# The gate of 16-expert slots on VectorE in pairs out of PSUM, between the operations of a sort

**Profile.** The page is one execution under the profiler, slowest core; times in us unless marked ns, Lnnn a source line. Parts: engine busy times, 40 slices in busy tenths (PEclk is TensorE's granted clock), DMA queues, the critical chain, the costliest instruction groups (busy, mean ns, idle before and its releaser), DMA issues. The chain is left out here.

```text
span 3452.8 us, 47594 instructions
## 1 busy us (share of the span) xinstructions
PE 2487.0 (72%) x13594; PEld 1226.2 (36%) x13596; DVE 2347.2 (68%) x4122; ACT 1741.7 (50%) x3385; POOL 1505.5 (44%) x1171
## 2 busy tenths in 40 slices
PE   5999898999999466536666256778887186756748
PEld 1222222222222123335555135556665044533312
DVE  4887868878788278879998387666665155633367
ACT  2887877878788356524444233334545142223410
POOL 1211211212110015569999652246674567877400
PEclk9999999999999667669999566767777598878968
DMA  8355253351641112236666301111111121111225
GB/s 256 104 162 144 63 166 80 112 169 38 169 112 52 68 52 85 88 106 195 194 194 194 97 21 24 33 32 33 33 15 28 29 56 35 35 29 45 55 80 225
DMA packets 255898, 319.99 MB, mean 93 GB/s; under 512 B 71788, under 2 KB 191916, under 8 KB 255160
## 3 DMA queue, kind: packets, MB, share of 16 engines
q1 hardware_dynamic: 230072, 297.20, 28.6%
q0 software_dynamic: 25600, 20.17, 3.2%
HBM read 170.26 MB, written 147.00 MB: 92 GB/s over the span
## 5 line engine op out<-in xcount | busy, mean ns | idle before, releaser
L2200 DVE TENSOR_TENSOR arena<-banks,arena 128x512 f32<-128x512 f32 x512 | 317.5, 682 | 95.7 <-PE banks L1091 76.8
L978 POOL TENSOR_TENSOR arena<-arena 128x256 f32<-128x256 f32 x144 | 355.6, 2502 | 27.5 <-ACT arena L1872 27.4
L2200 DVE TENSOR_TENSOR keys<-banks,arena 128x512 f32<-128x512 f32 x512 | 317.6, 682 | 65.1 <-PE banks L1091 43.6
L1750 ACT ACTIVATE arena<-arena 128x512 f32<-128x512 f32 x512 | 287.9, 619 | 137.4 <-DVE arena L2200 88.5
L1038 POOL DMA_INDIRECT arena<-src_dram,edges_now x272 | 301.2, 1107 | 94.7 <-issue 76.2
L1091 PE MATMUL banks<-arena 96*128 96x512 bf16 x1024 | 291.2, 400 | 50.1 <-DVE arena L2200 39.4
L1750 ACT ACTIVATE keys<-keys 128x512 f32<-128x512 f32 x512 | 280.7, 616 | 46.8 <-PE banks L1114 39.8
L1929 ACT ACTIVATE arena<-arena,mx 128x128 f32<-128x128 f32 x256 | 99.6, 391 | 330.6 <-DVE mx L2533 330.5
L909 POOL TENSOR_TENSOR work<-work,keys 128x512 f32<-128x512 f32 x32 | 41.0, 1280 | 509.6 <-ACT keys L1686 509.6
L1013 POOL DMA_INDIRECT arena<-dst_dram,arena x192 | 202.2, 1053 | 66.3 <-issue 65.7
L1573 PE MATMUL banks<-arena 128*128 128x160 bf16 x1740 | 158.1, 247 | 93.3 <-DVE arena L2731 92.9
(11 more groups left out here) (420 smaller groups left out, 5598.9 us busy)
## 6 DMA issues: line engine op xcount, KB each, us to landing
sorted_dram<-zeros SPq DMA_DIRECT2D x8, 8192.0 KB, 27.9
arena<-in_w SPq DMA_DIRECT2D x150, 384.0 KB, 3.8
arena<-parts_dram SPq DMA_DIRECT2D x192, 128.0 KB, 4.6
experts_dram<-keys SPq DMA_DIRECT2D x64, 256.0 KB, 2.0
keys<-experts_dram SPq DMA_DIRECT2D x8, 2048.0 KB, 8.4
parts_dram<-nodes SPq DMA_DIRECT2D x16, 768.0 KB, 3.3
slot_out_dram<-zeros SPq DMA_DIRECT2D x8, 1280.0 KB, 30.5
arena<-sorted_dram SPq DMA_DIRECT2D x150, 64.0 KB, 2.9
```

The costliest lines, as they stand in the source:

```text
L978: pool.tensor_tensor(slot_hid[:, j % RING], slot_silu[:, j % RING], slot_up[:, j % RING], ALU.mult)\
L1750: act.activation(a_slots[r % 2][:, j, :], p_slots[r % 2][:, j, :], ACT.Abs).then_inc(absolute, 1)
L2200: dve.tensor_tensor(p_slots[r % 2][:, j, :], banks[:, j, :], table[:, PER_GROUP * g + j, at:at + HALF], ALU.mult).then_inc(masked, 1)
```

**Old kernel.**

| | us |
|---|---|
| time, median of 3 | 3448.29 |
| lowest and highest | 3433.68, 3452.85 |
| the profiled execution: its own time, and its span | 3454.72, 3452.8 |
| TensorE busy (matmul) | 2487.0 (72%) |
| VectorE busy | 2347.2 (68%) |
| ScalarE busy | 1741.7 (50%) |
| GpSimd busy | 1505.5 (44%) |

**Reference program.**

```python
def _L2_ffn_ref(x, gate_w, gate_b, w1, w2, w3):      # 16 experts, hidden 256
    logits = jnp.einsum('bsd,de->bse', x, gate_w) + gate_b
    probs = jax.nn.softmax(logits, axis=-1)
    top_probs, top_idx = jax.lax.top_k(probs, 2)
    ...
    h1 = jnp.einsum('bsd,edh->bseh', x, w1)
    h2 = jnp.einsum('bsd,edh->bseh', x, w2)
    hidden = jax.nn.silu(h1) * h2                    # the gate
    expert_out = jnp.einsum('bseh,eho->bseo', hidden, w3)
    return jnp.einsum('bseo,bse->bso', expert_out, dispatch)

def _L3_ffn_ref(x, ..., edge_index):                 # graph attention over 524288 edges
    ...
    e_max = jax.ops.segment_max(e, dst, num_segments=M)
    denom = jax.ops.segment_sum(ee, dst, num_segments=M)
    agg = jax.ops.segment_sum(msg, dst, num_segments=M)
...
t = t + _L2_ffn_ref(_ln_t(t), ...)
t = t + _L3_attn_ref(_ln_t(t), ...)                  # windowed attention: the third loop
t = t + _L3_ffn_ref(_ln_t(t), ...)
```

**Patch.** VectorE makes the gate now, for two slots in one operation of 128x512: it reads the Silu halves from SBUF and the other halves straight from PSUM, so ScalarE's copy (L1872) and GpSimd's multiply (L978) go. Four PSUM banks hold the hidden halves in place of two. Behind each of the 72 pairs VectorE issues one operation of the sort, half a stage; TensorE's and ScalarE's waits count pairs. Ten stages (20 operations) follow behind the last pair, and 32 stages stand in the first two turns of the third loop, two for each step. The loops run a constant 18 groups, and the operations that made the number of groups go.

```diff
-SORT_HEAD = 62
+SORT_IN_SLOTS, SORT_BEHIND = 36, 10
+SORT_HEAD = SORT_IN_SLOTS + SORT_BEHIND
 EVEN, EVEN_RUN, EVEN_BLOCK = 320, 2, 64
 EVEN_TURN = 2
...
-        slot_silu, slot_up, slot_hid = (L2[name].rearrange("p (s n) -> p s n", s=RING)
-                                        for name in ("slot_silu", "slot_up", "slot_hid"))
+        slot_silu, slot_hid = (L2[name].rearrange("p (s n) -> p s n", s=RING) for name in ("slot_silu", "slot_hid"))
+        UP_BANKS = (2, 3, 6, 7)
...
-            pool.wait_ge(slots_known, 1)
-            groups = pool.value_load(groups_int[0:1, 0:1], min_val=0, max_val=SLOT_GROUPS)
-            with pool.Fori(0, SLOT_GROUPS) as c:
-                with pool.If(c < groups):
-                    for j in range(SLOT_GROUP):
-                        pool.wait_ge(slot_up_copied, c * SLOT_GROUP + (j + 3))
-                        pool.wait_ge(slot_mm, c * SLOT_GROUP + (j + 1))
-                        pool.tensor_tensor(slot_hid[:, j % RING], slot_silu[:, j % RING], slot_up[:, j % RING], ALU.mult)\
-                            .then_inc(slot_hid_ready, 1)
...
             def up(j, at):
                 pe.wait_ge(slot_xt, at + 1)
                 pe.wait_ge(slot_staged[j], c * 16 + (16 if j < AHEAD_SLOTS else 32))
-                pe.wait_ge(slot_up_copied, at + 1)
+                pe.wait_ge(slot_hid_ready, c * (SLOT_GROUP // 2) + (j // 2 + 1))
                 for n in range(2 * CHUNKS):
-                    last = pe.matmul(banks[:, 2 + j % 2, n * P:(n + 1) * P], staged[:, j, n * P:(n + 1) * P],
+                    last = pe.matmul(banks[:, UP_BANKS[j % RING], n * P:(n + 1) * P], staged[:, j, n * P:(n + 1) * P],
                                      xgt[:, j % RING, :], start=True, stop=True)
                 last.then_inc(slot_h, 1)
 
-            def down(j, at):
-                pe.wait_ge(slot_hid_ready, at + 5)
+            def down(j, at, pair):
+                pe.wait_ge(slot_hid_ready, pair + 3)
                 pe.wait_ge(slot_y_ready, at + 3)
...
-                        turn(n)
-                        down((j - BEHIND) % SLOT_GROUP, at - BEHIND)
+                for j in range(SLOT_GROUP):
+                    at = c * SLOT_GROUP + j
+                    up(j, at)
+                    n = (j + 2) % SLOT_GROUP
+                    pe.wait_ge(slot_loaded[n], c * 16 + (32 if n < 2 or n >= AHEAD_SLOTS else 16))
+                    turn(n)
+                    down((j - BEHIND) % SLOT_GROUP, at - BEHIND, c * (SLOT_GROUP // 2) + (j // 2 - BEHIND // 2))
             for n in range(SLOT_GROUP - BEHIND, SLOT_GROUP):
-                down(n, groups * SLOT_GROUP - (SLOT_GROUP - n))
+                down(n, SLOT_GROUPS * SLOT_GROUP - (SLOT_GROUP - n), (SLOT_GROUPS * SLOT_GROUP - BEHIND) // 2)
...
-                with act.If(c < groups):
-                    for j in range(SLOT_GROUP):
-                        at = c * SLOT_GROUP + j
-                        act.wait_ge(slot_h, at + 1)
-                        act.wait_ge(slot_hid_ready, at + 1)
-                        act.activation(slot_silu[:, j % RING], banks[:, 2 + j % 2, 0:HIDDEN], ACT.Silu)
-                        act.activation(slot_up[:, j % RING], banks[:, 2 + j % 2, HIDDEN:2 * HIDDEN], ACT.Copy)\
-                            .then_inc(slot_up_copied, 1)
-                        turned((j + 2) % SLOT_GROUP, at + 2)
-                        output(j, at - BEHIND, c)
+                for j in range(SLOT_GROUP):
+                    at = c * SLOT_GROUP + j
+                    act.wait_ge(slot_h, at + 1)
+                    act.wait_ge(slot_hid_ready, c * (SLOT_GROUP // 2) + (j // 2 + 1))
+                    act.activation(slot_silu[:, j % RING], banks[:, UP_BANKS[j % RING], 0:HIDDEN], ACT.Silu)\
+                        .then_inc(slot_silu_ready, 1)
+                    turned((j + 2) % SLOT_GROUP, at + 2)
+                    output(j, at - BEHIND, c)
             for j in range(BEHIND):
-                output(j, groups * SLOT_GROUP - (BEHIND - j), groups)
+                output(j, SLOT_GROUPS * SLOT_GROUP - (BEHIND - j), SLOT_GROUPS)
...
-            for n, (signal, amount) in enumerate(((slot_y_ready, 2), (slot_mm, 2), (slot_hid_ready, 4),
-                                                   (slot_up_copied, 2), (slot_out[0], 16), (slot_out[1], 32),
+            for n, (signal, amount) in enumerate(((slot_y_ready, 2), (slot_mm, 2), (slot_hid_ready, 2),
+                                                   (slot_silu_ready, 2), (slot_out[0], 16), (slot_out[1], 32),
...
-            go(dve.tensor_copy(slot_at, slot_start))
-            go(dve.tensor_copy(groups_int[:], ends[:, EXPERTS - 1:EXPERTS]))
-            go(dve.tensor_scalar(groups_int[:], groups_int[:], SLOT_GROUP - 1, None, ALU.add))
-            dve.tensor_scalar(groups_int[:], groups_int[:], SLOT_GROUP.bit_length() - 1, None, ALU.logical_shift_right)\
-                .then_inc(slots_known, 1)
+            dve.tensor_copy(slot_at, slot_start).then_inc(slots_known, 1)
...
             stages = [(phase, dist_log) for phase in range(1, COLS.bit_length()) for dist_log in range(phase - 1, -1, -1)]
-            assert len(stages) % 2 == 0 and SORT_HEAD + 2 * BLOCKS == len(stages)
-
-            def sort_stage(n):
-
-                if n:
+            assert len(stages) % 2 == 0 and SORT_HEAD + 4 * BLOCKS == len(stages)
+
+            def sort_half(step):
+
+                n, half = divmod(step, 2)
+                if n and half == 0:
                     dve.wait_ge(sort_step, 2 * n)
                 near, far, low, high = compared(keys[n % 2], keys[(n + 1) % 2], *stages[n])
-                dve.tensor_tensor(low, near, far, ALU.min).then_inc(sort_step, 1)
-                dve.tensor_tensor(high, near, far, ALU.max).then_inc(sort_step, 1)
-
-            for n in range(SORT_HEAD):
-                sort_stage(n)
+                if half == 0:
+                    dve.tensor_tensor(low, near, far, ALU.min).then_inc(sort_step, 1)
+                else:
+                    dve.tensor_tensor(high, near, far, ALU.max).then_inc(sort_step, 1)
+
+            def gate_pair(pair):
+
+                dve.wait_ge(slot_silu_ready, 2 * pair + 4)
+                dve.wait_ge(slot_mm, 2 * pair + 2)
+                at = 2 * pair % RING
+                dve.tensor_tensor(slot_hid[:, at:at + 2, :], slot_silu[:, at:at + 2, :],
+                                  banks[:, UP_BANKS[at]:UP_BANKS[at] + 2, HIDDEN:2 * HIDDEN], ALU.mult).then_inc(slot_hid_ready, 1)
+
+            N_PAIRS = SLOT_GROUPS * SLOT_GROUP // 2
+
+            for pair in range(N_PAIRS):
+                gate_pair(pair)
+                sort_half(pair)
+            for n in range(N_PAIRS, 2 * SORT_HEAD):
+                sort_half(n)
...
                     if stage is not None:
-                        sort_stage(stage + k)
+                        for step in range(2 * stage + 4 * k, 2 * stage + 4 * k + 4):
+                            sort_half(step)
...
             window_turn(-1, 1, False, False, True, stage=SORT_HEAD)
-            window_turn(0, 0, False, True, True, stage=SORT_HEAD + BLOCKS)
+            window_turn(0, 0, False, True, True, stage=SORT_HEAD + 2 * BLOCKS)
```

More of the change, by code:

```diff
@@ L198, in build @@
         L2 = carve([("staged", SLOT_GROUP * EXPERT_WORDS), ("xg", SLOT_GROUP * C),
-                    ("xgt", RING * P), ("slot_silu", RING * HIDDEN), ("slot_up", RING * HIDDEN),
+                    ("xgt", RING * P), ("slot_silu", RING * HIDDEN), ("slot_room", RING * HIDDEN),
                     ("slot_hid", RING * HIDDEN), ("slot_y", RING * C), ("slot_at", SLOTS),
@@ L383, in build @@
         slot_h = sem("slot_h")
-        slot_up_copied = sem("slot_up_copied")
+        slot_silu_ready = sem("slot_silu_ready")
         slot_hid_ready = sem("slot_hid_ready")
@@ L479, in build @@
         tally_int = L2["tally_int"].bitcast(I32)
-        groups_int = sb("groups_int", [P, 1], I32)
         slot_expert = L2["slot_expert"].bitcast(I32)
@@ L748, in _ @@
             sp.wait_ge(cleared, 32 * IMAGES)
-            groups = sp.value_load(groups_int[0:1, 0:1], min_val=0, max_val=SLOT_GROUPS)
             by_block = sorted_dram.ap().rearrange("(c p) n -> c p n", p=P)
@@ L787, in _ @@
-            sp.wait_ge(slot_y_ready, groups * SLOT_GROUP + 4)
-            sp.dma_start(slot_out_dram[bass.ds(groups * (SLOT_GROUP * P), BEHIND * P), :]
+                rows = slot_out_dram[bass.ds(c * (SLOT_GROUP * P), SLOT_GROUP * P), :]\
+                    .rearrange("(s p) n -> p s n", p=P)
+                blocks, experts = tables(c * SLOT_GROUP + AHEAD_SLOTS, SLOT_GROUP)
+                for j in range(SLOT_GROUP):
+                    n = (j + AHEAD_SLOTS) % SLOT_GROUP
+                    sp.wait_ge(slot_mm, c * SLOT_GROUP + (j + 3))
+                    load(blocks[j], n)
+                    stage(experts[j], n)
+                    if j % 2:
+                        at = (j - 1) % RING
```

(24 more changed lines are left out.)

**Effect.** Run time went up by 0.76%.

| | before | after |
|---|---|---|
| time, median of 7, same chips | 3435.61 us | 3462.21 us |
| lowest and highest | 3429.89, 3455.14 | 3459.74, 3480.65 |
| ratio, 95% interval | | 1.0076 [1.0043, 1.0108] |
| profiled execution: its own time, its span | 3454.72, 3452.8 | 3477.05, 3475.0 |

What follows compares the result with a forecast made beforehand. The prediction took TensorE and the transfers to bound the slots at 3.6 to 3.9 us a pair. Slots 90 us earlier, less 61 us given back in the two turns, made -29 us: 3421 us, range 3385 to 3455.

Steps and rivals of the forecast that it cites:

- The two engines held each other up: In the slots, VectorE's sort operations (2.70, 2.81 us) and GpSimd's gate (2.77 us) delay each other; sort alone takes 2.29 us.
- The durations on VectorE: In the slots, VectorE needs about 0.69 us for a pair's gate and 2.2 us for a sort operation, 2.9 to 3.1.
- The slots would take 3.6 to 3.9 us a pair and end 90 us earlier: TensorE and the transfers bound the slots: 72 pairs in about 268 us, ending near 1820 in place of 1910.
- The forecast's strongest doubt: Waits from gate to matmul to Silu to gate hold a slot at 2.3 us; slots end near 1880, time about 3479.
- Twenty sort operations behind the last pair would fit the gap of the first gather: After the slots, 45 us of sort fits the first image's gather, where VectorE idles 66.5 us, some 44 after the slots.
- The two turns would grow by 61 us: In the third loop's first two turns, 32 more sort operations at 2.2 us add 71 us, less 10 us of waits.
- The sum: Over the kernel, 90 us won in the slots and 61 us given back make -29 us, give or take the slot pace.
- the gates began: At the slots' start, the gates stand behind VectorE's preparation of the keys and start near 1550, not at 1535.

**Why the prediction was wrong.**

The main cause of the slowdown is sort work taken from the slots, where it cost little, and put where it costs nearly its full length. Under the slots the sort went from 124 operations to 72. Of the other 52, 32 went into the first two turns of the third loop, where VectorE was waiting only 16.2 us in all, and those turns took 190.5 us in place of 121.3. Twenty went beside the first gather of the slots' outputs, and from its start to the first turn it took 43.0 us in place of 29.0. That is 83 us, more than the 66 us by which the slots ended sooner. Under the slots the same work was cheap: with the new gate, 52 more operations, 115 us of work, lengthened them by 24.8 us, and with the old gate, 32 operations fewer, about 88 us of work, shortened them by 22.7 us. With the sort put back under the slots and the new gate kept, the kernel took 3401.35 us, 1.1% less than before the change and 1.9% less than after it. With the sort alone moved and the gate left on GpSimd, it took 3488.07 us, 1.5% more than before. So the gate (with its banks and constant loops) is a gain, the moved sort a larger loss, and the change is both.

Point by point:

- **The two engines held each other up: right.** The forecast read this from VectorE's sort and GpSimd's gate running without an idle moment at 2.7 to 2.8 us. Without GpSimd's gate beside it, the sort operation took 2.29 us after the change; without a sort operation beside it, GpSimd's gate took 0.72 us. The Trainium skill, page "SBUF — State Buffer", section "Who interferes with whom", says that a VectorE instruction with two SBUF inputs contends with a GpSimd instruction that reads SBUF, and that the later one is blocked for the whole instruction. The trace agrees: GpSimd's gate took 2.77 us beside a sort operation and 0.72 us alone.
- **The durations on VectorE: right.** The gate of a pair was put at 0.69 us and took 0.687.
- **The slots would take 3.6 to 3.9 us a pair and end 90 us earlier: missed, 4.17 us and 66 us.** This is the term that was most wrong, by 28 us (72 pairs in about 268 us forecast, 296.1 us measured from the first gate to the last). The forecast took TensorE and the transfers as the only bounds. It left out that ScalarE works in order and copies each output into a tile of four slots: at the new pace a store of two slots, 4.2 us from issue to landing, was not back in time, ScalarE stood still for up to 4.1 us, and the Silu behind it, the gate and the next matmul stood still with it. One such chain after the change, the copy (L1847), the Silu (L1856), the gate (L2426) and the output's matmul (L1354):

```profile
1717.26 0.28 ACT L1847 ACTIVATE arena<-banks 128x128 f32<-128x128 f32 x1 [3.81 <-DMA slot_out_dram<-arena]
1717.43 0.38 ACT L1856 ACTIVATE arena<-banks 128x256 f32<-128x256 f32 x1
1717.84 0.69 DVE L2426 TENSOR_TENSOR arena<-arena,banks 128x512 f32<-128x512 f32 x1 [4.22 <-ACT arena L1856]
1718.58 0.71 PE L1354 MATMUL banks<-arena 128*128 128x128 f32 x4 [0.85 <-DVE arena L2426]
```

  ScalarE's wait for stores, us in all and times, before the change (L1861) and after it (L1847):

```profile
L1861 ACT ACTIVATE arena<-banks x146: 271/278/346, 1535.6 to 1910.5; 128x128 f32<-128x128 f32 x146
...
  DMA slot_out_dram<-arena: 16.6, 10
```

```profile
L1847 ACT ACTIVATE arena<-banks x146: 272/278/321, 1546.0 to 1855.9; 128x128 f32<-128x128 f32 x146
...
  DMA slot_out_dram<-arena: 106.6, 48
```

  With a tile of eight slots, stored four at a time, this wait was gone, the pair took 3.88 us, and the first gate to the last was 20.5 us shorter; the kernel took about 28 us less by the ratios, and 16.3 us less up to the counting in the traces. The rest of the miss is spread over waits for loads and for matmuls, and part of the 20.5 us may have come by TensorE's clock, 0.94 after the change and 1.00 with the larger tile; no run here splits it further. The forecast's strongest doubt was another chain of waits, from gate to matmul to Silu and back with a sort operation between, at 4.6 us a pair. It named a time near the measured one, but not the wait: TensorE waited for the gate only 25.7 us in all. That chain did show, with 82.6 us of such waits, once the sort was put back under the slots, at 4.52 us a pair.
- **Twenty sort operations behind the last pair would fit the gap of the first gather: missed by 14 us.** They did fit VectorE's own idle time, and ended 13.8 us before it was needed. But they stand beside GpSimd's indirect transfers, which gather the slots' outputs by index, and slow them. From the first indirect transfer to the first turn it took 43.0 us in place of 29.0; with the new gate and none of these operations there, it took 28.9 us in one kernel and 29.0 us in another. The trace after the change shows both speeds in a row, on GpSimd while the last sort operation ends at 1901.3 us:

```profile
1897.89 2.02 POOL L981 DMA_INDIRECT arena<-slot_out_dram,arena  x1 [0.30 <-issue]
1900.21 1.90 POOL L981 DMA_INDIRECT arena<-slot_out_dram,arena  x1 [0.30 <-issue]
1902.42 0.94 POOL L981 DMA_INDIRECT arena<-slot_out_dram,arena  x1 [0.30 <-issue]
1903.67 0.94 POOL L981 DMA_INDIRECT arena<-slot_out_dram,arena  x1 [0.30 <-issue]
```

```profile
1896.80 2.29 DVE L2417 TENSOR_TENSOR keys<-keys 128x2048 f32<-128x2048 f32 x1
1899.01 2.29 DVE L2419 TENSOR_TENSOR keys<-keys 128x2048 f32<-128x2048 f32 x1
1915.13 0.69 DVE L2552 TENSOR_TENSOR arena<-arena,banks 128x512 f32<-128x512 f32 x1 [13.83 <-PE banks L1390]
```

- **The two turns would grow by 61 us: nearly right, 69.2 us.** Thirty-two operations at 2.21 us from start to start are 70.7 us. They filled 7 us of waits (VectorE's waits within the two turns were 16.2 us before and 9.2 us after) and not 10, and three sort operations were stretched while GpSimd multiplied and added the gathered rows, the longest to 5.70 us and by 7.7 us together.
- **The sum: forecast -29 us, found +18.6 us at the counting, +26.6 us by the medians.** The misses add up to it: 28 us for the pace of the slots, 14 us for the gather and 8 us for the turns, less 5 us since the gates began 10.4 us later than before and not 15, and 2 us more from the last gate to the gather. With the pace of the slots as forecast and the gather unharmed, the change would have come out near -23 us at the counting. All the while VectorE was idle 79 us in 250 of the slots. The forecast noted that only 72 operations lay there and did not ask what the time between them was worth: 52 more of them, 115 us of work, lengthened the gates' span by 24.8 us.

**What to carry to other kernels.**

Background work is cheap only beside a phase that another engine bounds: when such a phase gets faster, price each piece that leaves it at its full length in its new place, and first fill what idle time the phase still has. Before shortening a loop's cycle, look at every completion whose latency does not shrink with the cycle, such as a store of 3.5 us that hid under a cycle of 5.4 us and took 4.2 us under one of 4.17 us: in an in-order engine it comes back as a wait. Here a tile twice as deep, stored half as often, removed it. An idle gap of one engine during another's transfers is free only if the work put there doesn't slow those transfers.

**What the runs showed of the hardware that I had not expected.**

GpSimd's indirect transfers, each of which reads a column of row indices from SBUF and gathers those rows from HBM, took 1.9 to 2.0 us from start to end in most cases beside a VectorE sort operation (two f32 inputs and one output in SBUF) and 0.94 us alone; their spacing went from 1.25 us to 2.2 or 2.3 us, the spacing of the sort operations. The trace of the kernel before showed it already: the first gather, with VectorE idle, had 0.95 us, and the next one, beside the sort operations of the first turn, 2.03 us. So it could have been read before the sort was placed beside the first gather.

```profile
1944.36 0.95 POOL L992 DMA_INDIRECT arena<-slot_out_dram,arena  x1 [0.30 <-issue]
...
1967.22 2.03 POOL L992 DMA_INDIRECT arena<-slot_out_dram,arena  x1 [0.30 <-issue]
```

The same section of the Trainium skill's page "SBUF — State Buffer" tells of a probe in which an operation on two tensors did not stall a DMA, and infers as the reason that it takes only the read interface of the shared pair while descriptor generation needs the write interface. For these transfers the trace differs, 2.03 us beside 0.95, and the measurement decides here. Which part of them waits, the reading of the indices, to which the rule on two SBUF inputs cited above would apply, or the making of the descriptors, no run here tells.
